# Setup of a graph layer on one core: eight groups of squares summed ahead of the first numbers, nine projections ahead of the first unit

**Trace summary.** One profiled execution on the slowest core, in us unless ns is written; L12 is line 12 of the kernel. 1 busy time (PEld: TensorE's weight loads), 2 busy tenths in 40 slices (PEclk: granted clock), 3 DMA queues, 4 the chain that ended last, 5 costly groups with the idle time before them and its releaser, 6 DMA issues.

```text
span 939.4 us, 10206 instructions
## 1 busy us (share of the span) xinstructions
PE 882.4 (94%) x3096; PEld 547.8 (58%) x3096; DVE 780.7 (83%) x1408; ACT 399.2 (42%) x694; POOL 730.8 (78%) x646
## 2 busy tenths in 40 slices
PE   6489999999999999999999999999999999999970
PEld 6365545666656665666666666666666666665540
DVE  2689896499787988899888888898789887988976
ACT  5463244344333543354424443354334443354432
POOL 7443199987797979889798889798797989889750
PEclk9789999999999999999999999999999999999995
DMA  9999999999999999999999999999999999999500
GB/s 212 211 225 276 289 290 314 325 304 343 326 319 331 336 351 325 329 325 353 335 327 319 347 343 333 337 324 354 333 329 318 353 335 323 332 330 338 167 23 22
DMA packets 283909, 282.02 MB, mean 300 GB/s; under 512 B 9936, under 2 KB 281936, under 8 KB 283856
## 3 DMA queue, kind: packets, MB, share of 16 engines
q1 hardware_dynamic: 146768, 140.86, 52.8%
q10 hardware_dynamic: 134208, 132.66, 47.6%
q0 software_dynamic: 2880, 7.87, 2.8%
HBM read 277.15 MB, written 4.19 MB: 299 GB/s over the span
## 4 chain that ended last, share of the span: by engine, by line
PE 84%; DVE 7%; POOL 5%; issue 1%; ACT 1%; DMA 1%; ACTq 0%; POOLq 0%; DVEq 0%
PE psum L908 48%; PE psum L921 11%; PE psum L920 11%; PE psum L922 11%; PE psum L968 2%; POOL x_squares L799 2%; POOL a_low L828 1%; DVE a_in L370 1%; POOL x_squares L800 1%; PE psum L956 1%; PE psum L969 1%; DMA x_all<-x 1%; DVE psum L387 0%; DVE psum L386 0%; DVE y L549 0%
## 5 line engine op out<-in xcount | busy, mean ns | idle before, releaser
L828 POOL TENSOR_TENSOR a_low<-a_in,a_high 128x512 fp32r<-128x512 f32 x472 | 589.7, 1283 | 104.8 <-ACT a_high L633 104.4
L370 DVE STREAM_TRANSPOSE a_in<-a_in 128x2048 f32<-128x2048 f32 x256 | 574.5, 2287 | 68.0 <-DMA a_in<-adj 66.7
L908 PE MATMUL psum<-a_in,L 128*128 128x512 f32 x1104 | 516.1, 594 | 0.0
L633 ACT ACTIVATE a_high<-a_in 128x1024 fp32r<-128x1024 f32 x236 | 248.4, 1057 | 443.7 <-issue 206.3
L908 PEld LDWEIGHTS psum<-a_in,L 128*128 128x128 f32 x1104 | 207.7, 190 | 167.4 <-issue 146.6
L920 PE MATMUL psum<-a_high,L_high 128*128 128x512 f32 x472 | 280.3, 594 | 2.4 <-POOL a_low L828 2.4
L921 PE MATMUL psum<-a_low,L_high 128*128 128x512 f32 x472 | 187.7, 398 | 0.0
L922 PE MATMUL psum<-a_high,L_low 128*128 128x512 f32 x472 | 186.9, 396 | 0.0
L920 PEld LDWEIGHTS psum<-a_high,L_high 128*128 128x128 f32 x472 | 89.2, 189 | 72.0 <-issue 60.9
L921 PEld LDWEIGHTS psum<-a_low,L_high 128*128 128x128 f32 x472 | 89.2, 189 | 65.8 <-issue 55.5
L922 PEld LDWEIGHTS psum<-a_high,L_low 128*128 128x128 f32 x472 | 88.7, 188 | 21.5
(11 more groups left out here) (196 smaller groups left out, 540.1 us busy)
## 6 DMA issues: line engine op xcount, KB each, us to landing
a_in<-adj SPq DMA_DIRECT2D x260, 512.0 KB, 10.3
a_in<-adj ACTq DMA_DIRECT2D x252, 512.0 KB, 11.7
x_rows<-x POOLq DMA_DIRECT2D x32, 128.0 KB, 6.4
x_all<-x SPq DMA_DIRECT2D x28, 128.0 KB, 4.4
out<-y POOLq DMA_DIRECT2D x28, 128.0 KB, 5.7
out<-y SPq DMA_DIRECT2D x6, 64.0 KB, 1.7
x_all<-x ACTq DMA_DIRECT2D x4, 64.0 KB, 3.2
x_all<-x SPq DMA_DIRECT2D x4, 64.0 KB, 2.2
```

The costliest lines, as they stand in the source:

```text
L370: v.transpose(unit, unit).then_inc(unit_turned, 1)
L633: a.activation(a_high[:, h % HIGH_SLOTS, :, :].rearrange("p i (g r) -> p g i r", r=R), a_in[slot][:, :, columns_of(at)].rearrange("p g (i ...
L828: last = g_e.tensor_tensor(a_low[slot][:, :, columns], a_in[slot][:, :, columns], rounded.bitcast(F32), ALU.subtract)
L908: last = t_e.matmul(bank, L[:, UNIT_TILES * w + i, :], a_in[slot][:, :, at + R * i:at + R * (i + 1)], start=begins and i == (SPLIT_TILES i ...
```

**Old kernel.**

| | before |
|---|---|
| median of 3 runs (range) | 948.03 us (945.22 to 950.19) |
| profiled execution, its own time | 941.61 us |
| its span | 939.4 us |
| TensorE busy | 882.4 us (94%) |
| TensorE in the chain that ended last | 84% |
| VectorE busy | 780.7 us (83%) |
| GpSimd busy | 730.8 us (78%) |
| ScalarE busy | 399.2 us (42%) |
| TensorE busy between 106 and 800 us | all of it, at granted clock 1.00 |
| last square of x by GpSimd ends | 35.4 us |

**Computes.**

```python
h     = h_mul(x, embed)                  # exp0(log0(x) @ embed)
h     = h_add(h, embed_bias)
neigh = exp0(adj @ log0(h))              # adj 8192 x 8192: nearly all of the work
out   = h_mul(concat(x, neigh), layer)
out   = h_add(out, layer_bias)
y     = layernorm(x + out)
# log0(y) = artanh(min(|y|, 1-1e-6)) * y / |y|,  exp0(v) = tanh(|v|) * v / |v|
```

**Patch.** The second group of x is loaded by SyncE's queue alone, no longer half by ScalarE's. VectorE sums the squares of groups 0 to 7 of x, with those of u, then makes the first half's norms; the squares of groups 8 to 11 are summed after the first log is asked for, those of 12 to 15 after the second. The first log and tanh stand one group later in ScalarE's program. Sums of u ahead of the first unit are two fewer, the first turn of adj stands behind the scale, and nine projections, not six, stand ahead of unit 0, three of them behind the first scaled rows on ScalarE.

```diff
--- before.py
+++ after.py
@@ -35,7 +35,7 @@
 PART = ALL_TILES // PARTS
 PART_UNITS = PERIOD // PARTS
 X_SQUARES = 4
-PX_AHEAD = 6
+PX_AHEAD = 9
 IN_SLOTS = 6
 
 
@@ -343,7 +343,7 @@
         @block.sync
         def _(sp):
             for n in range(len(X_LOADS)):
-                load_x_part(sp, n, range(QUADS) if n >= 2 else QUADS_OF_SP)
+                load_x_part(sp, n, range(QUADS) if n > 0 else QUADS_OF_SP)
             sp.dma_start(w_x[:, 0:D], layer[0:P, :]).then_inc(layer_in, DMA)
             sp.dma_start(w_v[:, 0:D], layer[P:2 * P, :]).then_inc(layer_in, DMA)
             sp.dma_start(b_layer[:, :], layer_bias.rearrange("(a n) -> a n", a=1).to_broadcast([P, D]))\
@@ -589,26 +589,27 @@
             dot_rows(enumerate(((w_embed, b_embed, w_embed[:, D:D + 1]), (b_embed, b_embed, b_sq[:, 0:1]))))
             norms, ask_first_log, ask_first_tanh, coefs_and_h, ask_h_log, scale = number_stages(0)
             for g in range(PART_UNITS):
-                reduce_x(2 * g)
-                reduce_x(2 * g + 1)
+                reduce_x(g)
                 reduce_u(g)
             norms()
             ask_first_log()
-            for g in range(PART_UNITS, PART_UNITS + 3):
-                reduce_u(g)
+            for g in range(PART_UNITS, PART_UNITS + X_SQUARES):
+                reduce_x(g)
+            reduce_u(PART_UNITS)
             ask_first_tanh()
             dve.wait_ge(layer_in, 3 * DMA)
             dve.wait_ge(bias_done, 2)
             dot_rows(enumerate(((w_x, b_layer, w_x[:, D:D + 1]), (w_v, b_layer, w_v[:, D:D + 1]),
                                 (b_layer, b_layer, b_sq[:, 1:2])), 2))
-            reduce_u(PART_UNITS + 3)
+            reduce_u(PART_UNITS + 1)
             coefs_and_h()
             ask_h_log()
-            turn(0, 0)
+            for g in range(PART_UNITS + X_SQUARES, PERIOD):
+                reduce_x(g)
             scale()
-            for n in range(1, TURNED_EARLY):
+            for n in range(TURNED_EARLY):
                 turn(0, n)
-            first = [(LATE_SUMS + i // 2, lambda g=g: reduce_u(g)) for i, g in enumerate(range(PART_UNITS + 4, PERIOD))]
+            first = [(LATE_SUMS + i // 2, lambda g=g: reduce_u(g)) for i, g in enumerate(range(PART_UNITS + 2, PERIOD))]
             first += zip(LATE_DVE, number_stages(1))
             schedule(blocks, first, lambda m: [], chain, PAIR_DVE, SHORT_DVE, LAST_DVE)
 
@@ -748,25 +749,25 @@
             act.dma_start(w_embed[:, 0:D], embed).then_inc(embed_in, DMA)
             act.dma_start(b_embed[:, :], embed_bias.rearrange("(a n) -> a n", a=1).to_broadcast([P, D]))\
                 .then_inc(embed_in, DMA)
-            load_x_part(act, 1, QUADS_OF_ACT)
             take_first_log, take_first_tanh, take_h_log = number_stages(0)
             for g in range(PERIOD + 1):
                 if g < PERIOD:
                     lift_x(g)
                 if g > 0:
                     take_u(g - 1)
-                run(((11, take_first_log), (12, take_first_tanh)), g)
+                run(((12, take_first_log), (13, take_first_tanh)), g)
             load_adj(act, 0, FILLED_BY_SP, QUADS_OF_ACT)
-            take_px(0)
+            for g in range(4):
+                take_px(g)
             take_h_log()
-            take_px(1)
-            take_px(2)
+            for g in range(4, 6):
+                take_px(g)
             scale_L(0)
-            take_px(3)
+            take_px(6)
             scale_L(1)
+            for g in range(7, PX_AHEAD):
+                take_px(g)
             load_adj(act, 0, FILLED_BY_SP + 1, QUADS_OF_ACT)
-            for g in range(4, PX_AHEAD):
-                take_px(g)
             scale_L(2)
             scale_L(3)
             act.wait_ge(x_squared, PERIOD)
```

**Outcome.** The kernel now needs 0.52% less time.

| | before | after |
|---|---|---|
| median of 14 runs (range) | 943.37 us (939.21 to 950.50) | 938.22 us (932.55 to 948.12) |
| ratio after / before, 95% interval | | 0.9948 [0.9923, 0.9973] |
| profiled execution, its own time | 941.61 us | 945.20 us |
| its span | 939.4 us | 943.0 us |

The kernel after is 0.5% faster: 5.2 us between the medians, where 14.7 us were forecast. The profiled execution after is one of its longest and the one before one of its shortest, so the two spans must not be subtracted to get the effect; but the two traces show where time comes and goes.

What follows compares the result with a forecast made beforehand. The prediction took TensorE to set the time from unit 0 to the tail. From 948 us it took 12 us for unit 0's earlier start and 2.7 us for three projections, giving 933.3 us; predicted 933.5 us, range 928 to 939.5.

Steps and rivals of the forecast that it cites:

- When unit 0 starts: Setup ahead of the big product: numbers start at about 24.7 us, scale at 46.6, unit 0 at 50; 12 us gained.
- 2.7 us for three projections taken out of TensorE's busy stretch: Three projections at 0.89 us each move ahead of unit 0, hidden in the wait for L: 2.7 us gained.
- From unit 0 to the tail TensorE sets the time: From unit 0 at 62.2 us on, TensorE waits only 2.4 us for GpSimd's differences; its start and work count.
- The feared losses: adj too late for units 4 and 5, or second-half numbers for unit 16; each has 4 us or more to spare.
- Units 4 and 5: Early big product: adj may land too late for these units; 4 us or more to spare by the forecast's count.
- the second half's numbers for unit 16: May come too late, as unit 16 comes 15 us earlier; 4 us or more to spare by the forecast's count.
- The rival, half a clock for eight units: Pause ahead of unit 0 halves TensorE's clock: 3.44 us more per unit, near 961 us; slower by over 0.5%: 0.02.

Runs made afterwards that it cites:

- light form: Kernel after, reading 192 of 256 columns of adj per transfer behind the first six steps, against the kernel before: 925.11 us, ratio 0.9784.

**Why the prediction was wrong.**

The forecast was 933.5 us, from 948.03 us less 14.7 us; measured were 938.22 us against 943.37 us. Both the base and the gain were off: 948.03 was the median of only 3 runs, and 14 runs gave 943.37. That 938.22 us lies inside the forecast range of 928 to 939.5 us is luck: the base came out 4.7 us lower. A gain of 5.2 us from the base of the forecast would have ended at 942.8 us.

- **When unit 0 starts: right.** The forecast said that the numbers of the rows would start at 24.7 us, the scale stand at 46.6 and unit 0, the first piece of the big product, start at 50, 12 us earlier. They start at 22.1, the scale is made at 44.4 and unit 0 starts at 47.3 us, 14.9 us earlier (13.8 us in a second trace of the kernel after). Most of the extra 2.9 us comes from a part that the forecast passed over: with the second group of x loaded by SyncE's queue alone, GpSimd's first operation on it starts at 6.2 us instead of 8.3, and ScalarE's chain behind it moves by the same 2 to 3 us (the eighth group's squares from 23.2 to 20.5 us).
- **2.7 us for three projections taken out of TensorE's busy stretch: not had.** The change makes three more projections of x ahead of unit 0. From unit 0 to unit 20 TensorE took 80.8 us against 78.7 us before, although it had three projections of 0.89 us less to do. ScalarE was held for 2.8 to 3.3 us by each issue of a transfer, so that its copy of the projections (`take_px`) came late; TensorE paused 1.26 and 2.42 us, and behind the second pause it ran at half clock for 3.4 us. Together with the first item, 12.8 us of the forecast 14.7 us stood at unit 20 (12.7 us in the second trace, and 10.2 us between the two kernels with a quarter fewer bytes of adj).
- **"From unit 0 to the tail TensorE sets the time": the step that failed.** It rested on 2.4 us of waits in one execution of the kernel before. But the transfers of adj set the time too: with a quarter fewer bytes and nothing else changed, the kernel before took 936.03 us instead of 945.10. This is the main cause of the small gain as the traces show it: in the profiled execution of the kernel after (945.20 us) the lead of 12.8 us at unit 20 still stood at unit 144, and by unit 252 TensorE was 5.1 us behind. Of these 17.9 us, 9.5 are more waits of TensorE (11.7 us against 2.2). They are for finished blocks of the product that ScalarE copies (lifted blocks, 8.9 us), and for differences that GpSimd makes behind ScalarE's rounded copies of adj (2.8 us). Some 8.5 us (an estimate) are the cost of 17.1 us at half clock, in three stretches that go with these waits. A second trace lost 16.7 us at the same places of the schedule. With a quarter fewer bytes nothing was lost there, the change was worth 10.9 us (936.03 to 925.11 us), and the scatter was under 1 us. With the cut in one half only, whichever half, the kernel after took 927.2 and 925.9 us, so that the losses behind 500 us need whole transfers ahead of them as well.
- **How slow transfers reach TensorE.** Not through missing data: units of adj that VectorE had turned lay ready 7.9 us and more ahead of it around the largest loss. ScalarE stands in issues of 3 to 5.6 us each, and its lifted blocks and rounded copies come late. Issuing its refills one step later made the kernel slower (ratio 1.013 to before), but it left 232 of the 258 us of long issues, so it does not tell whether freeing ScalarE of them would save the lead. That the shortage is one of transfer time fits both this and the runs with fewer bytes; a kernel whose issues another engine makes was not run.
- **The feared losses did not come.** Units 4 and 5 and the second half's numbers for unit 16 were ready in time: none of TensorE's waits is for them. The rival, half a clock for eight units behind the pause ahead of unit 0, did not come either: between 10 us and unit 0 no wait of TensorE in this trace was over 1.5 us (12.8 us before), and the granted clock was 1.00 up to 60 us. But the mechanism was there, at other places: at half clock for 3.4 us from 67.9 us on, and for 6.8, 3.4 and 6.8 us behind 600 us. The forecast had no term for this.

What stays open is how much of the gain the usual execution loses to the transfers. The change was worth 5.2 us in one set (14 executions of each kernel, 2.5 to 7.3 us by the interval of the ratio) and 11.9 us in another (7 and 4 executions), with overlapping intervals. The 10.9 us with fewer bytes were measured in the second set, where they are no more than what the whole transfers gave. Against the first set they are twice the gain, and that comparison goes across sets. Both traces of the kernel after are of long executions (945.20 and 943.75 us), so they show the loss where it is large. Why one execution loses more than another was not measured.

The Trainium skill's page "DMA: Bandwidth & Descriptors", section "Issuing engines are not separate DMA queues", says that transfers started by different engines run on the same 16 DMA engines, and that starting them from several engines saves only the sequencer's time, which is usually small beside the transfer. The first half fits here: the engines' share stood at 1.10 while both ScalarE and SyncE issued. The second fits the usual issue, a median of 0.52 us beside 12.9 us to landing, but not all of them: 94 of ScalarE's 252 issues took over 1 us, 258 us in sum, and the measurement decides. The same page, section "Where 436 GB/s comes from", names about 358 GB/s as the limit of HBM for one core. Nothing in the traces speaks against it, as no stretch of 100 us moved more than 338 GB/s; an attribution of the shortage to HBM was not tested.

**What to carry to other kernels.**

An engine that is busy all the time is not yet the only limit: look at whether the reserve between the stages (turned units against their use, long issues) holds or sinks through the kernel. If it sinks, a head start may not last, and it should be priced as an upper bound. Look also at what else the engines that issue transfers do for the busy engine, and add to each of its pauses what the clock takes behind it. To test it, cut the bytes and leave the number of transfers and the schedule as they are: a gain and a collapse of the scatter show that the transfers share the limit. Measure the four kernels (old and new, whole and light) in one set, often enough that the difference of the two gains is clear of the noise; here it was not.

**What the runs showed of the hardware.**

- The share of the transfer engines stood at 1.10 both at 319 and at 335 GB/s, so that the share alone does not tell whether the transfers keep pace.
- ScalarE's issue of a 512 KB transfer took a median of 0.5 us and up to 5.6 us (kernel after): a median of 0.37 us with up to three of its transfers not yet landed, 3.1 us with five. The copies behind such an issue in its program started only after it.
- In the kernel after the granted clock fell to half at three of the four waits for a lifted block between 500 and 885 us (3.4, 1.6 and 2.4 us long; not at the one of 1.5 us), for 6.8, 3.4 and 6.8 us. A projection of four tiles took 2.02 us with the clock at half nearly throughout, and 1.05 us at full clock.
- The scatter between executions went with the transfers: 9 to 16 us for the full kernels (4 to 14 executions), 0.5 and 0.9 us with a quarter fewer bytes (4 each).
- In two of two cases the profiled execution of the kernel after was among its longest (945.20 us beside a median of 938.22, 943.75 beside 933.16), while its light form showed no such thing (924.81 beside 925.11), and with later refills the profiled execution was the shortest (953.50 beside 965.70). A profile can show more of a loss than the usual run has, so its own time belongs beside the median.
